# One tiny matmul behind the Exp of the layer-norm statistics, in a state-space and FFN layer on 8 cores

## What was changed

A function warm() issues one matmul of one column (K = 128, M = 1, N = 1) into pst0[64:65, 0:1], a place that nothing reads. ln_stats calls it once, behind the Exp that makes the row a, ahead of VectorE's product mu*a and ahead of the mid_hook. It lists the key srow in its reads, the key of the rows that Exp has just written and that VectorE's product writes next.

```
@@ -470,6 +470,11 @@
         def decb(c):
             return sdecay[:, c:c + 1].broadcast_to([128, TT])
 
+        def warm(rk):
+            P.emit("t", "matmul", pst0[64:65, 0:1], socd[:], socb[:],
+                   start=True, stop=True, reads=["socd", "socb"] + rk,
+                   writes=["warmk"])
+
         def ln_stats(src_ap, src_keys, ssq, sq_key, sob, ob_key, sq_eng="s",
                      mid_hook=None):
             sq_keys = sq_key if isinstance(sq_key, list) else [sq_key]
@@ -507,6 +512,7 @@
                    bias=np.float32(EPS), reads=["pst0"], writes=["srow"])
             P.emit("s", "activation", A_, A_, AF.Exp,
                    scale=np.float32(-0.5), reads=["srow"], writes=["srow"])
+            warm(["srow"])
             P.emit("v", "tensor_tensor", MUA, MU, A_,
                    ALU.mult, reads=["pst0", "srow"], writes=["srow"])
             if mid_hook is not None:
```

## The program it belongs to

```
def _L0_attn_ref(x, W_in, b_in, log_A, B_p, C_p, W_out, b_out, gamma, beta):
    h = jnp.einsum('bsd,ed->bse', x, W_in) + b_in      # x: (2, 8192, 1024)
    ...
    decay = jnp.exp(-jax.nn.softplus(log_A))
    def step(s, xt):
        s = s * decay + B_p * xt
        return (s, C_p * s)
    ...
    out = jnp.einsum('bse,fe->bsf', y, W_out) + b_out
    mu = out.mean(-1, keepdims=True)
    var = out.var(-1, keepdims=True)
    return (out - mu) * jax.lax.rsqrt(var + LN_EPS) * gamma + beta

def _L0_ffn_ref(...):            # weights fake-quantised to 8 bits, 1024 -> 4096 -> 1024
    h = qat_lora_linear(hidden_states, W_fc, b_fc, A_fc, B_fc)
    h = jax.nn.gelu(h, approximate=False)
    h = qat_lora_linear(h, W_proj, b_proj, A_proj, B_proj)
    return h

x = _layernorm(x + _L0_attn_ref(x, ...), axis=-1)
x = _layernorm(x + _L0_ffn_ref(x, ...), axis=-1)
```

## Where the time went without the edit

| what | value |
|---|---|
| time before, median of 3 runs | 1263.92 us (1263.73 to 1266.84) |
| the profiled execution: time, span of its slowest core | 1262.26 us, 1260.5 us |
| TensorE matmul busy | 780.0 us, 62% of the span |
| VectorE busy, ScalarE busy | 481.5 us (38%), 485.5 us (39%) |
| the chain that ended last, by engine | PE 50%, DMA 17%, DVE 10%, ACT 9%, issue 5% |
| mean granted TensorE clock of the slowest core | 0.907 |
| idle time of TensorE ahead of the broadcast matmuls until VectorE's row | 32.1 us |

### Profiler output for the unedited kernel

The page is one execution under the profiler, slowest core; times in us unless marked ns, Lnnn a source line. Parts: engine busy times, 40 slices in busy tenths (PEclk is TensorE's granted clock), DMA queues, the critical chain, the costliest instruction groups (busy, mean ns, idle before and its releaser), DMA issues.

```text
span 1260.5 us, 9538 instructions; the slowest of 8 cores (1251.5 to 1260.5 us)
## 1 busy us (share of the span) xinstructions
PE 780.0 (62%) x3002; PEld 295.4 (23%) x3002; DVE 481.5 (38%) x428; ACT 485.5 (39%) x582; POOL 57.9 (5%) x93
## 2 busy tenths in 40 slices
PE   0010154045157576787899799578658689988982
PEld 0000000000022222232344334123213234433330
DVE  0640179656335536315321302465740623302033
ACT  1011498079437232431623351374134146141602
POOL 0001000012100000000000000010000000001000
PEclk9999999999998778798999899789669799989995
DMA  7943389523432421340451165052043225214101
GB/s 215 333 162 133 116 285 316 186 80 117 144 132 101 151 83 67 104 164 2 141 192 67 61 208 198 1 166 101 1 133 101 100 67 196 72 67 136 65 1 67
DMA packets 50580, 158.50 MB, mean 126 GB/s; under 512 B 2674, under 2 KB 2804, under 8 KB 48468
## 3 DMA queue, kind: packets, MB, share of 16 engines
q1 hardware_dynamic: 26980, 73.85, 17.4%
q0 software_dynamic: 18352, 73.57, 17.1%
q10 hardware_dynamic: 5200, 10.49, 2.6%
HBM read 128.70 MB, written 29.36 MB: 125 GB/s over the span
## 4 chain that ended last, share of the span: by engine, by line
PE 50%; DMA 17%; DVE 10%; ACT 9%; issue 5%; DVEq 4%; ACTq 4%; SPq 0%; POOL 0%; POOLq 0%
PE pW L132 22%; PE pA L132 12%; PE pB L132 11%; DMA wstg<-winT 4%; DVEq L131 4%; ACTq L131 4%; PE pst L132 3%; ACT gsq L132 2%; PE pbc L132 2%; DMA wstg<-woutT 2%; DMA wproje<-qbuf 2%; DVE sot L132 2%; DVE sstb L132 2%; DVE samax L132 1%; DVE sxt L132 1%
## 5 line engine op out<-in xcount | busy, mean ns | idle before, releaser
L132 DVE TENSOR_TENSOR pst<-pst,srow_ab 1x512 f32<-1x512 f32 x12 | 8.5, 705 | 216.3 <-ACT srow_ab L132 148.9
L132 DVE TENSOR_REDUCE samax<-wraw 128x1 f32<-128x1024 f32 (+1 forms) x40 | 74.4, 1859 | 41.3 <-DMA wraw<-wfcT 34.6
L132 PE MATMUL pW<-sbfA,swout 128*128 128x512 bf16 x256 | 68.1, 433 | 27.5 <-ACT sot L132 14.3
L132 PE MATMUL pA<-sbfA,swin 128*128 128x512 bf16 x160 | 45.9, 439 | 60.7 <-DMA swin<-wine 35.7
L132 ACT ACTIVATE wraw<-wraw,sscal 128x1024 f32<-128x1024 f32 (+1 forms) x40 | 66.5, 1662 | 31.8 <-DVE sscal L132 31.8
L132 DVE TENSOR_SCALAR qbuf<-wraw 128x1024 bf16<-128x1024 f32 (+1 forms) x40 | 40.6, 1014 | 94.8 <-ACT wraw L132 68.8
L132 DVE TENSOR_TENSOR gaf<-pW,gaf 128x512 f32<-128x512 f32 x16 | 11.1, 692 | 169.3 <-PE pW L132 169.3
L132 PE MATMUL pst<-sid,samax 128*1 128x128 f32 x2 | 0.7, 371 | 112.5 <-DVE samax L132 112.5
L132 ACT ACTIVATE sG<-pW,sbfc,sscal 128x512 bf16<-128x512 f32 x64 | 49.8, 778 | 50.6 <-PE pW L132 49.7
L132 PE MATMUL pbc<-srow_ab,so1f 1*128 1x512 f32 (+1 forms) x56 | 40.5, 810 | 45.3 <-DVE srow_ab L132 32.1
L132 ACT ACTIVATE wstgb<-wstg 128x1024 bf16<-128x1024 f32 x16 | 16.9, 1055 | 118.0 <-DMA wstg<-winT 73.6
(11 more groups left out here) (133 smaller groups left out, 1362.0 us busy)
## 6 DMA issues: line engine op xcount, KB each, us to landing
wraw<-wfcT SPq DMA_DIRECT2D x4, 4096.0 KB, 37.6
s<-wfce SPq DMA_DIRECT2D x8, 2048.0 KB, 8.1
wraw<-wprojT SPq DMA_DIRECT2D x6, 2048.0 KB, 15.9
gx<-wproje SPq DMA_DIRECT2D x6, 2048.0 KB, 9.6
gb<-wproje POOLq DMA_DIRECT2D x6, 2048.0 KB, 10.8
wfce<-qbuf POOLq DMA_DIRECT2D x8, 1024.0 KB, 8.9
wproje<-qbuf POOLq DMA_DIRECT2D x32, 256.0 KB, 2.4
gwin<-wfce SPq DMA_DIRECT2D x4, 2048.0 KB, 8.2
```

Of the source, the lines that this page charges most:

```text
L132: ins = getattr(eng, method)(*args, **kwargs)
```

## On the chip

Change in run time: +2.9%.

| | before | after |
|---|---|---|
| median time, 10 runs each | 1265.19 us | 1301.97 us |
| ratio, 95% interval | | 1.0293 [1.0269, 1.0318] |
| profiled execution: time, span of its slowest core | 1262.26, 1260.5 us | 1299.38, 1297.6 us |
| TensorE matmul busy | 780.0 us | 783.0 us |
| granted TensorE clock, mean of each core | 0.906 to 0.911 | 0.898 to 0.904 |

The ratio makes 37 us of 1265 us.

What follows compares the result with a forecast made beforehand. The row chain on ScalarE and VectorE was taken to end the wait in the layer-norm statistics calls, with all added delay on the path. Terms of 23, 8 and 2 us sum to 33, taken as 32: 1296 us, range 1284 to 1305.

Steps and rivals of the forecast that it cites:

- the hooks would start 4.4 us later: In the four calls whose hook is 32 matmuls, the hook waits for the Exp: start at 557.4 instead of 553.0 us.
- TensorE taking its instructions in order: In the hooked calls, the new matmul stands ahead of the hook, so the hook must wait for the Exp too.
- four hooks of 32 matmuls: Calls whose hook is 32 matmuls: 4.4 us of stall plus an estimated 1.4 us of clock, 4 x 5.8 = 23 us.
- The clock's share: Behind the idle, the hook of 32 matmuls pays part of the low clock's price: an estimated 1.4 us per call.
- two hooks of 16 matmuls: Calls whose hook is 16 matmuls: broadcast some 4.5 us later, less about 0.5 hidden, 2 x 4 = 8 us.
- the hook for 5.3 us: In the two calls whose hook is 16 matmuls, the hook between Exp and broadcast was taken as about 5.3 us.
- The hiding: In the two calls whose hook is 16 matmuls, about 0.5 us of the later broadcast disappears behind ScalarE.
- six calls without a hook: Only VectorE's product waits, for one tiny matmul: an estimated 6 x 0.3 = 2 us.
- a microsecond off: Total taken as 32 us instead of 33, because some of the clock lost may be lost in another place already.
- The strongest way to the other side: Matmul keeps the granted clock up; gains in hookless calls and behind hooks pay for stalls: about 1262 us; faster 0.02.

## Afterwards

### Why the prediction was right

The kernel became 37 us slower, and the main cause is that TensorE now stands still until the Exp, with work behind the waiting matmul that does not need the Exp. This work is the hook: FFN matmuls, 32 or 16 of them, put between the statistics and the broadcasts in six of the twelve calls to cover the chain of short operations on ScalarE and VectorE that makes the rows. The idle that the wait leaves in front of the hook is called the hole here. With the matmul still in all twelve calls and only its dependence on the Exp taken away, the kernel took 1264.83 us, ratio 0.9994 [0.9971, 1.0017] to the kernel before; with the dependence it took 1301.97 us, ratio 1.0293. With the dependence in the six calls with a hook alone the ratio was 1.0256 [1.0203, 1.0310].

- The prediction said that the hooks would start 4.4 us later. That held: 4.5 to 4.7 us in each of the six hooked calls, in the mean of the cores. It rested on TensorE taking its instructions in order, and no matmul of a hook did start before the waiting one. In the hole from 553.20 to 557.50 us no matmul ran, and the one weight load that the view counts there, at 557.50 us, is that of the one-column matmul itself. The Trainium skill says in "TensorE: Matmul & The Clock Gate", section "Architectural detail: the array is 16× 32×32, not 1× 128×128", that TensorE's queue is a partial reorder window that can pull weight loads ahead of matmuls in flight. In this hole the trace shows none of the hook's weight loads pulled ahead of the waiting matmul.
- It charged four hooks of 32 matmuls with 5.8 us each, 4.4 of stall and 1.4 of clock. They measured 5.4, 5.9, 5.5 and 5.7 us, 22.5 instead of 23. The clock's share was right too: the hooks took 8.6 to 8.9 us instead of 7.2 to 7.9.
- It charged two hooks of 16 matmuls with 4 us each, 4.5 less 0.5 hidden behind ScalarE, and this was the term that was mis-sized. The broadcasts came 5.3 and 4.9 us later, 10.3 together instead of 8. The prediction took the hook for 5.3 us, which is what eight matmuls at the low clock and eight at the full one take; from its first matmul to the broadcast it took 6.0 us, nearly all of them at the low clock, and in the first round it began 0.24 us behind the Exp's end. The hiding did happen: ScalarE's copy of the first broadcast came only 4.7 and 4.3 us later, 9.0 together. The next FFN matmuls came 5.0 and 4.5 us later.
- It charged six calls without a hook with 2 us. The traces show 2.4; with the matmul in these calls alone the time was 1267.50 us, ratio 1.0014 [0.9983, 1.0044], so the runs by themselves cannot tell it from nothing. The reason is visible all the same: VectorE's product overwrites a row under a key that the matmul reads, so it waits for the matmul and starts 0.46 us behind the Exp, where it was 0.14.
- It took a microsecond off because some clock was lost in other places already. No trace shows this. The calls alone make 35.2 us; the other 2.3 us lie between the calls, and this sum differs between the traces of the experiments from -0.8 to 3.2 us without relation to the hooks. So of the 5 us between the 32 forecast and the 37 measured, about 2 are the short hooks, 1 is what was taken off, and what the rest is stays open.
- The strongest way to the other side was that the matmul would keep TensorE's clock up. It did not: the broadcast behind it took 2.04 us in a call without a hook, as before, and the mean granted clocks of the cores fell from between 0.906 and 0.911 to between 0.898 and 0.904.

How much of the cost is wait, and how much is clock? In one more kernel TensorE did 16 matmuls whose results are thrown away in each of the six holes, with the wait for the Exp left in. It took 1285.55 us, ratio 1.0166 [1.0112, 1.0220]. The difference to 1.0293 is 16 us, with some 7 us of uncertainty by the intervals: about that much is what working instead of idling gives back. 11 of the 16 us show inside the six calls; whether the other 5 are real stays open. Some 2 of the 11 are not a cost of the change, for the filled hooks of 32 took 7.0 us, less than the 7.2 to 7.9 us of the kernel before, whose hooks had begun at a low clock too.

### What to carry to other kernels

A matmul of 0.16 us costs what its semaphore costs: ask what stands behind the waiting instruction on its engine, and put anything that waits for a long chain behind the work that was meant to cover that chain. (No run here moved the matmul behind the hook; the run without its wait shows what is to be had, the whole 37 us.) An extra reader of a key is also an extra wait for the next writer of it, here 0.3 us on VectorE. And an idle of 4.5 us ahead of dense matmuls is to be counted with its clock: working through six of them gave back about 16 of the 37 us.

### What was not expected of the hardware

The fall of the granted clock can trail the idle. In the kernel before, TensorE idled from 545.6 to 550.0 us with a granted clock of 1.00 throughout, and its next matmuls began at full pace, two in about 0.21 us, before they dropped to two in 0.42 us. The windows of the kernel before (core 7), first this idle, then the hook behind it:

```profile
545.60:550.00 4.40, 0.00 (x0) 0.00 (x0) 0.00 (x0) 4.03 (x2) 0.17 (x1) 1.00 0.74 207
```

```profile
553.00:560.50 7.50, 7.50 (x33) 3.17 (x32) 1.39 (x2) 3.09 (x4) 0.88 (x1) 0.92 0.44 151
```

In the kernel after, a second hole follows this idle, from 553.20 to 557.50 us, and stands at 0.50 throughout, 1.2 of 2.4 GHz; the hook of 32 behind it ran at 0.79. In stage_D_tail(1, 1) the hole stands alone. Its windows in the kernel after (core 7), the hole and then the hook of 16 matmuls:

```profile
609.60:614.00 4.40, 0.06 (x1) 0.02 (x1) 0.70 (x1) 3.09 (x4) 0.00 (x0) 0.82 0.42 164
614.10:620.20 6.10, 6.10 (x18) 2.12 (x17) 0.68 (x1) 2.06 (x2) 0.00 (x0) 0.58 0.00 0
```

Here the clock fell within the hole, which has a mean of 0.82, and the hook behind it ran at 0.58. It took 6.1 us, where with the hole filled it took 3.6; the hook of 32 behind the second of two holes took 8.9 us, where with the hole filled it took 7.0. So the price is paid by the work behind the idle, and a single hole cost its hook no less than the second of two did.

TensorE can run a matmul ahead of ones that were emitted before it. Without its wait, the one-column matmul stands 0.6 to 1.3 us ahead of the last statistics matmul in all twelve calls on all eight cores (550.80 against 552.07 us in one of them), though it was emitted behind it. With its wait, no matmul of the hook passed it. Why the one is passed and the other not, no run here shows.

A load of ScalarE's function table, ahead of the Ln, sits in the chain that TensorE now waits for. The timeline of the kernel after (core 7), stage_D_head(1), first round:

```profile
554.79 1.28 ACT L132 ACT_TABLE_LOAD   x1 [0.92 <-DVE pst L132]
556.08 0.59 ACT L132 ACTIVATE srow_ab<-pst 1x512 f32<-1x512 f32 x1
```

The Trainium skill gives about 1283 ns for a table load in "ScalarE: Activation LUTs", section "What ACT_TABLE_LOAD costs"; the trace agrees, with 1.28 us. It also adds a drain of about 1.38 us to each switch; here the Ln follows the load within 0.02 us, so this trace shows no such drain behind it. In a call that needed no load, the first one with the matmul in the calls without a hook alone, TensorE's idle ahead of the one-column matmul was shorter, 3.07 us against 4.34 us.
